# Sharing element-wise work between ScalarE and VectorE in the last stages of a four-layer transformer sandwich

## What was changed

- The mean is taken out by TensorE: a, z and s are turned by a product with `cmat` (identity minus 1/128) and not by a transpose, so the mean corrections (`mean_a`, `mean_d`, `mean_s`) go.
- Squares, centrings, copies and the rounding tails exist on two engines; the order says for every sequence which does it. `after` adds the waits that this needs. The last sum (`add_o`) is on VectorE in one pass over PSUM; `norm_o` on ScalarE and `add_o` on GpSimd go.
- The root is exp(0.5 ln x), so the decay needs one table set, in single steps (`decay`, `decay2`, `rest_r`, `log_r`, `root_r`) with four buffers for two.
- The quantization of the weights is cut into 20 single steps, `weight` on GpSimd into five.
- The written-out order starts at step 20 of the blocks, not at step 26; the tables of banks are new; `keep_busy` makes 15 products, not 38.

```diff
+MAGIC1, MAGIC0 = 0.71875 * 2 ** 22, 1.25 * 2 ** 22
-B_A = (4, 6, 5, 4, 0, 5, 2, 3)
+B_A = (4, 6, 4, 6, 4, 6, 4, 6)
...
+            def constants():
+                pool.tensor_scalar(cmat[:], ident[:], -1.0 / P, None, ALU.add).then_inc(s["late_ready"], 1)
...
+            def turn_centered(dst, src, signal):
+                for c in range(C):
+                    last = pe.matmul(dst[:, c * P:(c + 1) * P], src[:, c * P:(c + 1) * P], cmat[:], start=True, stop=True)
+                last.then_inc(signal, 1)
...
-                turn(bank[B_A[n]], row(xT, n), s["a_turned"])
+                turn_centered(bank[B_A[n]], row(xT, n), s["a_turned"])
...
-            def mean_a(n):
-                pool.wait_ge(s["rsa_ready"], n + 1)
-                pool.wait_ge(s["mu0_done"], n + 1)
-                shift(n, mva[:, n, :, 0], rsa[:, n, :], nmu0, nmu1, "mu1_done")
...
+            def inv_a(n, summed):
+                pool.wait_ge(s["sta_ready"], n + 1)
+                rsqrt(vea[:, n, :], rsa[:, n, :], *mean_sq(n, acca, mva, summed), EPS).then_inc(s["rsa_ready"], 1)
...
+            def square_a(n, **by):                        # ScalarE
+                act.wait_ge(s["a_turned"], n + 1)
+                after(act, by)
+                square(n, bank[B_A[n]], acca, "sta_ready")
...
+            def log_r(n):
+                act.activation(xr[n % 4], xr[n % 4], ACT.Ln, bias=least[:], scale=0.25).then_inc(s["ln_done"], 1)
+            def root_r(n):
+                act.activation(xr[n % 4], xr[n % 4], ACT.Exp, scale=0.5).then_inc(s["root_done"], 1)
...
+            def affine(n, dst, gain, off, done):          # VectorE: center_h, center_e, center_x
+                for c in range(C):
+                    o = slice(c * P, (c + 1) * P)
+                    last = dve.tensor_scalar(dst[:, o], row(res, n)[:, o], gain[:, n, c:c + 1], off[:, n, c:c + 1],
+                                             ALU.mult, ALU.add)
+                last.then_inc(s[done], 1)
+            def stats_1(n, **by):                         # VectorE, for square1
+                dve.wait_ge(s["a_added"], n + 1)
+                after(dve, by)
+                stats(n, row(res, n), st_1, mv_1, "sq1_done")
+            def add_o(n):
+                dve.wait_ge(s["rso_ready"], n + 1)
+                scaled_sum(n, row(res, n), bank[B_O[n]], rso, row(res, n), "o_added")
...
-                step(dve.scalar_tensor_tensor(out=sc[:, 0:blocks], in0=mx[:, 0:blocks], scalar=1.0 / 6.0,
-                                              in1=tiny[:].broadcast_to([P, blocks]), op0=ALU.mult, op1=ALU.max))
+                step(dve.tensor_scalar(sc[:, 0:blocks], mx[:, 0:blocks], 1.0 / 6.0, 1e-12, ALU.mult, ALU.max))
...
+            def quant_weight(k):
+                g, k = k // 10, k % 10
+                need(dve, "wq_step", 10 * g + k)
...
+                elif k == 7:
+                    ins = dve.tensor_tensor(q, q, m, ALU.add)
...
+                ins.then_inc(s["wq_step"], 1)
...
-            for t in range(-4, 18):
+            for t in range(-4, 13):
                 slot(t)
...
+            v_side(23); stats2b(18); z_side(23); rest1(21); quant_weight(6); norm2b(18); quant_weight(7); stats1(22)
...
-            sum2(27); sum1(31); inv1(30); inv_a(0); inv1(31); mean_a(0); inv2(27); round1(30); sum2(28); round1(31)
+            inv2(25); sum2(26); inv_a(0, VAR); round1(29); inv2(26); sum1(30); sum1(31); sum2(27); inv1(30); inv1(31)
...
-            turn_e(3, r_done=3); keep_busy(1); gate_r(3, xT_ready=4); gate_i(3, i_done=3); keep_busy(4)
-            turn_q(0, r_done=4)
-            keep_busy(5); turn_s(2, silu_done=23); fc1(6, 0, hT_ready=7); turn_z(5, zT_ready=6); fc1(6, 1, xq_ready=1)
+            turn_z(4, zT_ready=5); fc1(5, 2, hT_ready=7); fc1(5, 3, i_done=2); turn_q(0, rr_done=5)
+            turn_s(1, silu_done=7); gate_up(0, 0, xq_ready=1, silu_done=22); gate_up(0, 1, i_done=3, silu_done=21)
```

More of the change, by code:

```diff
@@ L37 @@
 LAST = STEPS - NB
-B_A = (4, 6, 5, 4, 0, 5, 2, 3)
[L39 to L52, removed]
+B_A = (4, 6, 4, 6, 4, 6, 4, 6)
+B_H = (5, 0, 0, 6, 6, 2, 1, 5)
+B_F = ((4, 5, 1, 5), (0, 2, 5, 1), (0, 1, 2, 2), (0, 2, 1, 2), (2, 4, 6, 4), (2, 0, 1, 6), (5, 0, 6, 0), (1, 5, 5, 3))
+B_Z = (2, 0, 4, 0, 4, 4, 0, 3)
+B_Y = (4, 3, 4, 0, 4, 4, 0, 3)
+B_E = (0, 1, 0, 4, 1, 6, 5, 5)
+B_R = (0, 1, 0, 4, 1, 6, 1, 5)
+B_I = (1, 6, 3, 2, 1, 2, 3, 0)
+B_S = (2, 5, 2, 2, 6, 4, 0, 3)
+B_Q = (4, 6, 4, 1, 4, 0, 6, 5)
+B_G = ((4, 3, 6, 6), (6, 2, 6, 2), (4, 0, 2, 1), (1, 1, 6, 0), (3, 5, 0, 5), (0, 0, 6, 3), (1, 0, 2, 4), (5, 1, 0, 3))
+B_U = ((0, 2, 1, 0), (4, 3, 1, 4), (5, 1, 4, 5), (6, 3, 4, 5), (6, 1, 2, 6), (6, 5, 1, 0), (3, 4, 1, 6), (4, 2, 6, 5))
+B_T = ((5, 6, 6), (6, 5, 2), (0, 5, 4), (2, 3, 2), (6, 2, 6), (6, 3, 5), (6, 3, 6), (3, 4, 5))
+B_O = (2, 2, 4, 5, 4, 5, 6, 5)
+B_W = (5, 6, 1)
+B_V = 4
 def sandwich(nc, x, wa, wo, w1, w2, vb, wri, vecs, q1, q2, s1, s2, wgu, wd, out):
@@ L323, in inv2, with weight @@
                 pool.tensor_tensor(rs2[:, n % 2, :], ve2[:, n % 2, :], nhalf[:], ALU.pow).then_inc(s["rs2_ready"], 1)
[L325 to L336, removed]
+            def constants():
+                pool.wait_ge(s["ident_ready"], 2)
+                pool.tensor_scalar(cmat[:], ident[:], -1.0 / P, None, ALU.add).then_inc(s["late_ready"], 1)
+                pool.memset(least[:], 1e-30).then_inc(s["late_ready"], 1)
+                pool.memset(magic0[:], MAGIC0).then_inc(s["late_ready"], 1)
+            def weight(k):
+                if k == 0:
+                    pool.wait_ge(s["ffn_in"], 64)
+                    ins = pool.tensor_scalar(w1f[:], q1_sb[:], -128.0, None, ALU.add)
+                elif k == 1:
+                    pool.wait_ge(s["w1f_step"], 1)
+                    ins = pool.tensor_tensor(w1f[:], w1f[:], s1_sb[:], ALU.mult)
+                elif k == 2:
+                    ins = pool.tensor_scalar(w2f[:], q2_sb[:], -128.0, None, ALU.add)
+                elif k == 3:
+                    pool.wait_ge(s["w1f_step"], 3)
+                    ins = pool.tensor_tensor(w2f[:], w2f[:], s2_sb[:], ALU.mult)
+                else:
+                    pool.wait_ge(s["vec_in"], 16)
+                    ins = pool.tensor_scalar(b2h[:], vec_sb[:, 7:8], 0.5, None, ALU.mult)
+                ins.then_inc(s["w1f_step"], 1)
             def round1(n):
@@ L363, in slot @@
                 at(sum1, 2 * t - 12)
-            for t in range(-4, 22):
+            for t in range(-4, 16):
                 slot(t)
-            def rsqrt(n, name, v, r, mean_sq, scale, eps):
-                p = n % 2
[L371 to L375, removed]
@@ L391, in inv_1 @@
[L391 to L404, removed]
@@ L436, in tail_x, with rsqrt, mean_sq @@
-            def tail_x(n):
-                p = n % 2
-                pool.wait_ge(s["qx_done"], n + 1)
+            def rsqrt(v, r, src, scale, eps):
+                step(pool.tensor_scalar(v, src, scale, eps, ALU.mult, ALU.add))
+                return pool.tensor_tensor(r, v, nhalf[:], ALU.pow)
+            def mean_sq(n, acc, mv, summed):
+                return (acc[:, n, :], 1.0 / P) if summed else (mv[:, n, :, 1], 1.0)
+            def inv_a(n, summed):
+                pool.wait_ge(s["sta_ready"], n + 1)
+                rsqrt(vea[:, n, :], rsa[:, n, :], *mean_sq(n, acca, mva, summed), EPS).then_inc(s["rsa_ready"], 1)
@@ new lines, in gain_h, with ratio_h @@
+            def gain_h(n, summed):
+                pool.wait_ge(s["sq1_done"], n + 1)
+                pool.wait_ge(s["mu0_done"], n + 1)
+                src, scale = mean_sq(n, acc1, mv_1, summed)
+                step(rsqrt(veg[:, n, :], rsg[:, n, :], src, scale * (1.0 + EPS), EPS * EPS))
+                pool.tensor_tensor(off1[:, n, :], nmu0[:, n, :], rsg[:, n, :], ALU.mult).then_inc(s["nn_done"], 1)
+            def ratio_h(n, summed):
+                step(rsqrt(ve_1[:, n, :], rs_1[:, n, :], *mean_sq(n, acc1, mv_1, summed), EPS))
+                step(pool.tensor_tensor(rs_1[:, n, :], rs_1[:, n, :], rsg[:, n, :], ALU.mult))
+                pool.tensor_tensor(rs_1[:, n, :], rs_1[:, n, :], veg[:, n, :], ALU.mult).then_inc(s["ratio_done"], 1)
@@ new lines, in inv_d, with inv_2 @@
+            def inv_d(n, summed):
+                pool.wait_ge(s["std_ready"], n + 1)
+                rsqrt(ved[:, n, :], rsd[:, n, :], *mean_sq(n, accd, mvd, summed), EPS).then_inc(s["rsd_ready"], 1)
+            def inv_2(n, summed):
+                pool.wait_ge(s["sq2_done"], n + 1)
+                step(rsqrt(ve_2[:, n, :], rs_2[:, n, :], *mean_sq(n, acc2, mv_2, summed), EPS))
+                pool.tensor_tensor(off2[:, n, :], nmu0[:, n, :], rs_2[:, n, :], ALU.mult).then_inc(s["off2_done"], 1)
@@ new lines, in inv_s, with inv_3 @@
+            def inv_s(n, summed):
+                pool.wait_ge(s["sts_ready"], n + 1)
+                rsqrt(ves[:, n, :], rss[:, n, :], *mean_sq(n, accs, mvs, summed), EPS).then_inc(s["rss_ready"], 1)
+            def inv_3(n, summed):
```

(166 more changed lines are left out.)

684 lines of the change are left out of this document (382 added, 302 removed).

## The program it belongs to

```python
x = L0_attn_x                                  # 8 x 512 x 128, float32
x = x + _layernorm(_L0_attn_ref(_layernorm(x), ...))   # four blocks: linear attention, then an MLP
x = x + _layernorm(_L0_ffn_ref(_layernorm(x), ...))    # "a" -> h -> silu -> z
x = x + _layernorm(_L1_attn_ref(_layernorm(x), ...))   # gates, decay, scan over time ("s")
x = x + _layernorm(_L1_ffn_ref(_layernorm(x), ...))    # FP4 gated MLP ("o")

def _layernorm(x, eps=1e-05):
    m = mean(x); v = var(x)
    return (x - m) / sqrt(v + eps)

def _L0_ffn_ref(x, ...):       # inner norm, fc1, silu, fc2
    h = (x - mu) * rsqrt(var + EPS) * ln_gamma + ln_beta
    return x + 0.5 * (silu(h @ w1 + fc1_bias) @ w2 + fc2_bias)

def _L1_attn_ref(x, W_r, W_i, lambd):
    r = sigmoid(x @ W_r.T); i = sigmoid(x @ W_i.T)
    log_a = 8.0 * r * log_sigmoid(lambd)
    b = sqrt(maximum(1 - exp(2 * log_a), 0)) * (i * x)
    return scan(h_t = exp(log_a_t) * h_(t-1) + b_t)

def fp4_quant_dequant(x):      # blocks of 16 along the last axis
    scale = maximum(max(abs(xb)) / 6, 1e-12)
    return grid(round(abs(xb / scale))) * sign(xb) * scale   # grid 0, .5, 1, 1.5, 2, 3, 4, 6

def _L1_ffn_ref(x, w_gate, w_up, w_down):      # inputs and weights both quantized
    h = silu(fp4_linear(x, w_gate)) * fp4_linear(x, w_up)
    return fp4_linear(h, w_down)
```

## Baseline

| | kernel before |
|---|---|
| time, median of three | 710.54 us |
| the profiled execution: its time, its span | 709.97 us, 708.1 us |
| PE, DVE, ACT, POOL busy over the span | 611.5, 538.2, 560.6, 417.0 us |
| of that in 440 to 540 us (100 us) | PE 89.2, DVE 65.1, ACT 94.6, POOL 61.4 us |
| of that in 540 to 680 us (140 us) | PE 106.8, DVE 134.7, ACT 81.1, POOL 97.9 us |

### Its profile

One profiled execution on the slowest core, in us unless ns is written; L12 is line 12 of the kernel. 1 busy time (PEld: TensorE's weight loads), 2 busy tenths in 40 slices (PEclk: granted clock), 3 DMA queues, 4 the chain that ended last, 5 costly groups with the idle time before them and its releaser, 6 DMA issues. The chain is left out here.

```text
span 708.1 us, 8557 instructions
## 1 busy us (share of the span) xinstructions
PE 611.5 (86%) x2295; PEld 356.7 (50%) x2295; DVE 538.2 (76%) x1654; ACT 560.6 (79%) x1098; POOL 417.0 (59%) x543
## 2 busy tenths in 40 slices
PE   3669999999799699999999999997989787675874
PEld 2235656664465455556566655543444554453563
DVE  7675778777877967877787956547589999999960
ACT  2969899988689589888999889999997759543443
POOL 6144464756556344574546679746567666686574
PEclk9969999999999899999999999999999979997996
DMA  9000000000000000000000000000000000000002
GB/s 267 36 0 2 1 12 7 0 27 0 1 19 1 1 27 0 0 5 1 0 1 0 1 1 1 1 1 1 1 0 1 0 0 16 0 16 1 28 3 59
DMA packets 13103, 9.63 MB, mean 14 GB/s; under 512 B 960, under 2 KB 11648, under 8 KB 13056
## 3 DMA queue, kind: packets, MB, share of 16 engines
q1 hardware_dynamic: 13056, 9.09, 4.4%
HBM read 6.99 MB, written 2.10 MB: 13 GB/s over the span
## 5 line engine op out<-in xcount | busy, mean ns | idle before, releaser
L842 PE MATMUL bank<-x1h,w1h 128*128 128x512 f32 x128 | 85.0, 664 | 4.1 <-DVE x1l L1257 4.1
L322 POOL TENSOR_SCALAR ve<-mv 128x4 f32<-128x4 f32 x32 | 16.5, 517 | 117.6 <-DVE mv L1244 117.3
L853 PE MATMUL bank<-hS,iT 128*128 128x512 f32 x128 | 66.1, 600 | 0.0
L853 PE MATMUL bank<-rT,iT 128*128 128x512 f32 x128 | 65.4, 593 | 0.0
L1215 DVE BATCH_NORM_STATS2 st<-bank 128x6 f32<-128x128 f32 x128 | 28.4, 284 | 42.0 <-PE bank L786 42.0
L535 ACT ACTIVATE hS<-bank,vb_sb 128x512 f32<-128x512 f32 x64 | 43.8, 686 | 19.8 <-PE bank L844 19.6
L998 PE MATMUL bank<-wguT,xT 128*128 128x352 f32 x128 | 47.4, 505 | 8.2 <-ACT att L731 2.6
L844 PE MATMUL bank<-x1h,w1l 128*128 128x512 f32 x128 | 50.7, 396 | 0.0
L843 PE MATMUL bank<-x1l,w1h 128*128 128x512 f32 x128 | 50.7, 396 | 0.0
L535 ACT ACTIVATE rT<-bank,vb_sb 128x512 f32<-128x512 f32 x64 | 43.6, 683 | 0.1
L786 PEld LDWEIGHTS bank<-ident,rT 128*128 128x128 f32 x192 | 24.7, 146 | 34.9 <-issue 22.3
(11 more groups left out here) (248 smaller groups left out, 1930.6 us busy)
## 6 DMA issues: line engine op xcount, KB each, us to landing
res<-in_x SPq DMA_DIRECT2D x8, 256.0 KB, 4.5
iT<-in_w SPq DMA_DIRECT2D x8, 256.0 KB, 3.1
out_x<-res SPq DMA_DIRECT2D x8, 256.0 KB, 2.3
iT<-in_wa SPq DMA_DIRECT2D x4, 193.5 KB, 3.3
q_sb<-in_q SPq DMA_DIRECT2D x2, 256.0 KB, 4.9
s_sb<-in_s SPq DMA_DIRECT2D x2, 256.0 KB, 5.7
iT<-in_wo SPq DMA_DIRECT2D x4, 64.0 KB, 1.9
wgu_sb<-in_wgu SPq DMA_DIRECT2D x2, 128.0 KB, 5.0
```

Source lines behind the costliest of these rows:

```text
L842: pe.matmul(bank[c % 2][:], hi, x1h[n % 2][:], start=True, stop=False)
L853: mm = pe.matmul(bank[2][:], w2s[n // NB % 2][:, c * P:(c + 1) * P], hq4[c][:], start=(c == 0), stop=(c == K - 1))
```

## Expected

The prediction took TensorE as the limit to about 440 us, then ScalarE, then VectorE from 540 to 685. It summed 710.5 - 12 - 27 - 3 to about 669 us, 652 to 690 in 8 cases of 10.

## Measured

Faster: a run takes 6.0% less time than it did.

The changed kernel takes 667.52 us (median of four, 666.54 to 669.35) where the kernel before takes 710.73: a ratio of 0.9395, 95% interval 0.9371 to 0.942, 43.2 us less. The profiled execution took 666.63 us, its span is 664.8 us.

The account below looks back on a forecast made before the run.

Parts of the forecast that it names:

- three gains: Whole kernel: 12 us from the stalls, 27 us from VectorE's idle time, 3 us from the last rounding tail.
- small terms: VectorE's tail work roughly even at 200 us in 440 to 680; TensorE's added and dropped products even.
- The stall: Blocks, 180 to 200 and 240 to 250 us: VectorE's unbroken weight quantization starves TensorE; about 12 us, nearly all given back.
- The fill of VectorE: Behind the blocks, 440 to 540 us: VectorE idle 35 of 100 us gets filled; 27 us expected back.
- The work moved: Tail: VectorE's losses and gains roughly even; ScalarE loses norm_o, 14 centrings, several squares, some 25 us net.
- The last tail: End of the kernel: the last rounding tail, moved to VectorE, gives 3 us.
- The scale steps: Tail, VectorE: 16 scale steps at 0.8 to 1.08 us become plain operations.
- A set of statistics: Tail, VectorE loses 15 sets, 1.75 us each: four at 280 ns and four aggregates at about 157.
- TensorE, held even: TensorE: centring products cost about 24 us more, 23 fewer junk products give back about 20.
- The way named to a slower end: Tail: fixed order blocks an engine, TensorE's clock falls to 0.66; 45 us lost gives about 714 us; slower 0.07.
- two large terms: The stalls in the blocks, about 12 us, and VectorE's idle time in 440 to 540 us, 27 us.

## Looking back

### Why the prediction was right

The main cause of the 43.2 us: ScalarE and VectorE, which took turns at being the limit behind the blocks, now work side by side, and a stall of TensorE ahead of them is gone. With the quantization of the weights back in two unbroken chains, the rounding tails all on GpSimd, and squares, statistics and centrings each on their old engine, the rest of the change left in, the kernel took 708.85 us against 667.52: 41.3 of the 43.2 us. The forecast was 669 us, the sum of three gains taken off 710.5 us; small terms beside them were held at nothing or even.

- **The stall, priced at 12 us.** The forecast was that VectorE starves TensorE while it quantizes the weights in one go, and that single steps between other work give that back. With only the two chains put back the kernel took 11.7 us more. At the same step of the blocks (ScalarE's tenth load of the gelu table) the changed kernel is 14.9 us ahead of the kernel before, and 12.9 of it go when the chains are back. Right in place and size. TensorE was the limit there: in 180 to 200 us it is busy 19.52 of 20 us without the chain and 16.98 with it.
- **The fill of VectorE, priced at 27 us.** The forecast was that ScalarE's work, moved to VectorE, fills the third of 440 to 540 us in which VectorE was idle. VectorE's busy time there rose from 65.1 to 93.6 us. With the residual sums and centrings back on ScalarE the kernel took 20.2 us more, although VectorE then had 26 us less to do; with the sums of a, d and s back on VectorE it took 10.2 more. The two swaps pull in opposite directions, and each made the kernel slower: it is the share between the engines that pays, not the amount on one. How much the share is worth is known less exactly. The halves add up to 30.4 us when undone singly; the four parts undone together, less the single prices of the stall and of the rounding tails, leave 21.9 (an estimate); between the first scan and the last maximum over h the changed kernel gains 25.7.
- **The work moved, held at even for VectorE and 25 us less for ScalarE.** Over the whole execution VectorE's busy time rose by 9.6 us (538.2 to 547.8) and ScalarE's fell by 13.8 (560.6 to 546.8), so ScalarE's relief was put nearly twice too high. From 440 us to the end it fell from 187.8 to 162.2 us, but there the changed kernel is some 13 us further on, so that this is no confirmation of the 25.
- **The last tail, priced at 3 us.** The forecast counted only that the last of the passes that round h ends sooner on VectorE. It took 3.3 us there where GpSimd takes 5.8, so 2.5. But putting all seven rounding passes back on GpSimd cost 7.7 us: the other 5 were missed. In the trace of that kernel 3.5 us are lost before the last tail begins, and 1.8 behind it, where GpSimd comes late to the inverse roots of the last sums. The 3.5 fit with VectorE waiting behind GpSimd: about 10 us of its work were taken away, and its busy time fell by 1.8 us only. That the wait is the cause of all 3.5 is not shown.
- **The scale steps, priced as slow instructions (0.8 to 1.08 us) that would become cheap.** They became plain operations with one input, and still average 0.6 us. Their shortest cases in the kernel before took 0.19 and 0.25 us; in both kernels the long ones end within 0.1 us of the end of a GpSimd pass, so the mean was a wait and not the form of the instruction. The same wait had stretched the division of x, which the diff leaves alone (16.3 us before, 5.4 after). The forecast took a wait for a cost, and missed the 10.9 us beside it.
- **A set of statistics, priced at 1.75 us.** Moving 15 of them to VectorE raised its busy time by 16.0 us, 1.07 each: their instructions overlap, and mean times count is too much. In the sum it stood on both sides (15 sets off, nine on), so little came of it.
- **TensorE, held even.** The forecast set 24 us more for the centring products against 20 us less for 23 products fewer that nobody reads. Four centring products hold TensorE 0.89 us (425.31 to 426.20) against 0.44 for four transposes (424.87 to 425.31): 11 us for 24 tiles, not 24, so its balance was on the good side of even; its busy time fell by 20.8 us (611.5 to 590.7). The way named to a slower end had two parts. A lower clock with fewer such products did not come: the mean granted clock was 0.969 after 0.953, and with no such products at all the kernel took 666.78 us, though the clock in 540 to 600 us fell to 0.83. An order that blocks an engine at the head of its queue did not cost the gain either: VectorE is busy 198.5 of 210 us from 440 to 650 us.

The total was right because its two large terms were each read from the stage where they act, and putting each back cost about its price. That it came within 2 us is partly luck: the rounding tails were worth 5 us more than forecast, the relief of ScalarE was little more than half of the forecast, the division of x was missed, and the fill is known only to between 22 and 30 us. The parts undone singly add up to 49.8 us and together to 41.3, so they overlap by 8.5 us: a single one's price holds only beside the others.

### What to carry to other kernels

Read the fill of two engines stage by stage: where one is full and the other a third free, and some stages later it is the other way round, work that either can do is worth moving, even if the total stays the same. Cut a long chain on an engine that feeds the limit into single steps, and put them between the steady work. Before an instruction's mean is taken as its price, compare it with its shortest case: a gap between them can be a wait, and what ran on the other engines when the long cases ended shows for what.

### What the runs showed of the hardware

- A two-input operation on VectorE that started while a GpSimd pass over SBUF tiles ran ended only after that pass: 3.21 us where it takes 0.69 alone. Some operations with one input waited too (a scale step 2.31 us, shortest 0.18; a conversion to integers 2.69, shortest 0.43); a maximum over 128 x 1408 did not (1.62 us beside two passes).
- The two rounding passes over 128 x 1408 take 3.2 and 2.6 us on GpSimd and 1.6 each on VectorE. Giving seven passes to GpSimd freed VectorE of very little (1.8 us of about 10).
- Fifteen products that nobody reads, put in to hold TensorE's clock, were worth nothing here (666.78 us without them, 667.52 with them), although the granted clock in 540 to 600 us was 0.83 without them and 0.97 with them: VectorE was busy 55.55 and 56.05 of those 60 us.
